# Token statistics, pair chain and first codes placed earlier in a product-key stage

### What does this kernel compute?

```python
def _layernorm(x, axis=-1, eps=1e-05):
    m = jnp.mean(x, axis=axis, keepdims=True)
    v = jnp.var(x, axis=axis, keepdims=True)
    return (x - m) / jnp.sqrt(v + eps)
...
    def _L0_ffn_ref(inputs, gamma, beta, w_q, keys, key_in, key_out):
        x = inputs.reshape(b * n, d)
        mu = jnp.mean(x, axis=0)
        var = jnp.mean(jnp.square(x - mu), axis=0)
        xn = (x - mu) * jax.lax.rsqrt(var + BN_EPS) * gamma + beta
        q = (xn @ w_q.T).reshape(b, n, 2, h, kd).transpose(2, 0, 1, 3, 4)
        sim = jnp.einsum('pbnhd,hkpd->pbnhk', q, keys)
        s, i = jax.lax.top_k(sim, k)
        sx, sy = (s[0], s[1])
        ix, iy = (i[0], i[1])
        all_scores = (sx[..., :, None] + sy[..., None, :]).reshape(b, n, h, k * k)
        all_idx = (ix[..., :, None] * nk + iy[..., None, :]).reshape(b, n, h, k * k)
        scores, pk = jax.lax.top_k(all_scores, k)
        idx = jnp.take_along_axis(all_idx, pk, axis=-1)
        w_down = key_in[idx]
        w_up = key_out[idx]
        o = jnp.einsum('bnd,bnhkd->bnhk', inputs, w_down)
        o = jax.nn.gelu(o, approximate=False) * jax.nn.softmax(scores, axis=-1)
        return jnp.einsum('bnhk,bnhkd->bnd', o, w_up)
```

### What was edited?

Five things move. (1) The token statistics (`TokenNorms`, new) are taken by VectorE inside the last two turns of the chunked attention: pairs 0 to 6 and the variances of tiles 0 to 9 there, pair 7 and the other variances behind the last residual; GpSimd takes the first root there. (2) In the preparation the chain of the pairs comes first; a half of a `fused` job follows each pair on TensorE, and VectorE copies three of the eight pairs and the transposed keys in place of ScalarE. (3) The transposes of `key_in` come after all pairs: seven jobs, then the first tile's similarities, then nine more, whose low parts GpSimd makes from a whole copy in SBUF by ScalarE. (4) The batch norm of the first pair, its first tile's similarities, `choose` and `weigh` run in the preparation. (5) The main loop begins with `activations(0)`; ScalarE and GpSimd split `h_pair` ahead of the batch norm's output. Memory of the choice is allocated earlier, and `inv_sum` and `attnT` of the chunked attention lie in shared memory.

`choose` and `weigh` are the functions of the main loop, moved out of it, with `n` in place of `2 * i + t`.

```diff
+            norms = next_given.norms
+
+            def token_statistics(i, turn, *pairs):
+
+                if isinstance(i, int) and i == turn:
+                    for pair in pairs:
+                        norms.statistics(dve, pair)
+
             for i, _ in pairs_by_two(dve):
                 ln.statistics(dve, i + 2)
+                token_statistics(i, PAIRS - 2, 0)
+                token_statistics(i, PAIRS - 1, 3, 4)
+                if isinstance(i, int) and i == PAIRS - 1:
+                    norms.variances(dve, 0)
                 shift(i, 1)
                 ln.apply(dve, i + 2)
                 normalise(i, 0)
+                token_statistics(i, PAIRS - 2, 1, 2)
+                token_statistics(i, PAIRS - 1, 5)
                 shift(i + 1, 0)
                 add_residual(i, 0)
                 normalise(i, 1)
+                token_statistics(i, PAIRS - 1, 6)
                 empty_values(i)
                 add_residual(i, 1)
+            norms.shifts(dve, 0)
+            for b in range(2):
+                dve.wait_ge(residual[b].sem, residual[b].at(PAIRS - 1, 1))
+            norms.statistics(dve, PAIRS - 1)
+            norms.variances(dve, 1)
...
+class TokenNorms:
+    SPLIT = 10
+    def __init__(self, s, signals, x):
+        self.x = x
+        self.stats, self.mv = s.sb("token_stats", [P, NB, 6]), s.sb("token_mv", [P, NB, 2])
+        self.eps, self.rstd, self.shift_by, self.power = (s.sb(f"token_{n}", [P, NB]) for n in ("eps", "rstd", "shift", "power"))
+        self.spare = s.sb("token_spare", [1, 1])
+        self.links = Chain(signals.sem("token_links"))
+        self.power_set = signals.sem("token_power_set")
+        self.var_ready = signals.sem("token_var_ready")
+        self.rstd_ready = signals.sem("token_rstd_ready")
+        self.shift_ready = signals.sem("token_shift_ready")
+    def tiles(self, part):
+        return slice(0, self.SPLIT) if part == 0 else slice(self.SPLIT, NB)
+    def setup(self, pool):
+        pool.memset(self.power[:, :], -0.5).then_inc(self.power_set, 1)
+        pool.wait_ge(self.power_set, 1)
+    def statistics(self, dve, i):
+        for tile in range(2 * i, 2 * i + 2):
+            self.last = dve.bn_stats(self.stats[:, tile, :], self.x[:, tile, :])
+    def variances(self, dve, part):
+        tiles = self.tiles(part)
+        self.links.link(dve, self.last)
+        dve.memset(self.spare[:, :], 0.0)
+        for tile in range(NB)[tiles]:
+            last = dve.bn_aggr(self.mv[:, tile, :], self.stats[:, tile, :])
+        self.links.link(dve, last)
+        dve.tensor_scalar(self.eps[:, tiles], self.mv[:, tiles, 1], LN_EPS, None, ALU.add).then_inc(self.var_ready, 1)
+    def roots(self, pool, part):
+        tiles = self.tiles(part)
+        pool.wait_ge(self.var_ready, part + 1)
+        pool.tensor_tensor(self.rstd[:, tiles], self.eps[:, tiles], self.power[:, tiles], ALU.pow).then_inc(self.rstd_ready, 1)
+    def shifts(self, dve, part):
+        tiles = self.tiles(part)
+        dve.wait_ge(self.rstd_ready, part + 1)
+        dve.scalar_tensor_tensor(self.shift_by[:, tiles], self.mv[:, tiles, 0], -1.0, self.rstd[:, tiles], ALU.mult, ALU.mult) \
+            .then_inc(self.shift_ready, 1)
+    def apply(self, act, dst, tile):
+        return act.activation(dst, self.x[:, tile, :], ACT.Identity, bias=self.shift_by[:, tile:tile + 1],
+                              scale=self.rstd[:, tile:tile + 1])
...
+        def exponential(act, n):
+            act.wait_ge(weight_in, n + 1)
+            act.activation(weight[:, :, :], weight[:, :, :], ACT.Exp).then_inc(weight_exp, 1)
...
+            JOBS, BY_DVE = 16, range(WHOLE, WHOLE + 5)
+            VECTOR_COPIES = (1, 4, 6)
...
             def _(pool):
-                pool.memset(power[:, :], -0.5).then_inc(power_set, 1)
-                pool.wait_ge(power_set, 1)
-                pool.wait_ge(token_var_ready, 1)
-                pool.tensor_tensor(token_rstd[:, :], token_eps[:, :], power[:, :], ALU.pow).then_inc(token_rstd_ready, 1)
+                norms.roots(pool, 1)
+                pool.iota(ints[:, :], pattern=[[1, P]], base=0, channel_multiplier=0).then_inc(iota_made, 1)
                 pool.wait_ge(bn_var_ready, 1)
-                pool.tensor_tensor(rstd[:, :], var_eps[:, :], power[:, 0:KD], ALU.pow).then_inc(bn_rstd_ready, 1)
+                pool.tensor_tensor(rstd[:, :], var_eps[:, :], norms.power[:, 0:KD], ALU.pow).then_inc(bn_rstd_ready, 1)
+                pool.wait_ge(xb_high, 1)
+                pool.tensor_tensor(xb_first[1][:, :, :], xb[:, :, :], xb_first[0][:, :, :], ALU.subtract).then_inc(xb_low, 1)
+                for n in range(BY_DVE[-1] + 1, JOBS):
+                    pool.wait_ge(in_high, n - WHOLE + 1)
+                    pool.tensor_tensor(in_part(kiT[1], n), in_whole[n % 2][:, :], in_part(kiT[0], n), ALU.subtract) \
+                        .then_inc(in_low, 1)
             @block.tensor
             def _(pe):
                 def turn_in(n):
                     k, r = in_rows(n)
-                    pe.wait_ge(in_done[n % 2], n // 2)
+                    if n - 2 > BY_DVE[-1]:
+                        pe.wait_ge(in_high, n - 2 - WHOLE + 1)
+                    else:
+                        pe.wait_ge(in_done[n % 2], n // 2)
                     for j in range(4):
                         last = pe.transpose(in_bank[n % 2][:, j * P:(j + 1) * P], gel[:, r + j, k * P:(k + 1) * P], ident[:, :])
                     last.then_inc(in_turned[n % 2], 1)
-                def make_fused(n):
+                def turn_pair(i):
+                    pe.wait_ge(applied, i + 1)
+                    pe.wait_ge(pair_copied, max(i - 1, 0))
+                    for k in range(KD):
+                        for b in range(2):
+                            last = pe.transpose(pair_bank[i % 2][:, (2 * k + b) * P:(2 * k + b + 1) * P],
+                                                xn[i % 2][:, b, k * P:(k + 1) * P], ident[:, :])
+                    last.then_inc(pair_turned, 1)
+
+                def make_fused(n, half):
+
                     k, ax = n // 2, n % 2
-                    pe.wait_ge(fused_low, max(n - 1, 0))
-                    for h in range(H):
+                    if half == 0:
+                        pe.wait_ge(fused_low, max(n - 1, 0))
+                    for h in range(H // 2 * half, H // 2 * (half + 1)):
                         last = pe.matmul(key_bank[n % 2][:, h * NK:(h + 1) * NK], wq_nat[:, ax * H + h, k * P:(k + 1) * P],
                                          keysT[:, h, ax, :], start=True, stop=True)
-                    last.then_inc(fused_made, 1)
+                    if half == 1:
+                        last.then_inc(fused_made, 1)
...
-                for n in range(WHOLE):
+                for i in range(PAIRS):
+                    turn_pair(i)
+                    if i == 0:
+                        pe.wait_ge(keys_copied, 2)
+                    make_fused(i // 2, i % 2)
+                for n in range(BY_DVE[-1] + 1):
                     turn_in(n)
-                pe.wait_ge(keys_copied, 2)
-                make_fused(0)
-                make_fused(1)
-                for i in range(PAIRS):
-                    for n in in_jobs(i):
-                        turn_in(n)
-                    if i < 2:
-                        make_fused(2 + i)
-                    pe.wait_ge(applied, i + 1)
-                    pe.wait_ge(pair_copied, max(i - 1, 0))
+                pe.wait_ge(xb_low, 1)
+                pe.wait_ge(fused_low, 4)
+                for ax in range(2):
                     for k in range(KD):
-                        for b in range(2):
-                            last = pe.transpose(pair_bank[i % 2][:, (2 * k + b) * P:(2 * k + b + 1) * P],
-                                                xn[i % 2][:, b, k * P:(k + 1) * P], ident[:, :])
-                    last.then_inc(pair_turned, 1)
+                        last = split_product(pe, first_sim[ax][:, :], [part[:, k, 0:P] for part in xb_first],
+                                             [part[:, k, ax * 512:(ax + 1) * 512] for part in fused], k == 0, k == KD - 1)
+                last.then_inc(sims_ready, 1)
+                for n in range(BY_DVE[-1] + 1, JOBS):
+                    turn_in(n)
+
+            def copy_pair(eng, copy, i):
+                eng.wait_ge(pair_turned, i + 1)
+                if i >= 1:
+                    eng.wait_ge(pair_copied, i)
+                copy(hT[:, :, i * 2 * P:(i + 1) * 2 * P], pair_bank[i % 2][:, :].rearrange("p (k t) -> p k t", k=KD)) \
+                    .then_inc(pair_copied, 1)
             @block.scalar
             def _(act):
-                def copy_pair(i):
-                    act.wait_ge(pair_turned, i + 1)
-                    act.copy(hT[:, :, i * 2 * P:(i + 1) * 2 * P], pair_bank[i % 2][:, :].rearrange("p (k t) -> p k t", k=KD)) \
-                        .then_inc(pair_copied, 1)
-
                 def round_fused(n):
```

(271 more changed lines are left out.)

94 lines of the change are left out of this document (3 added, 91 removed).

### Where does the old version spend its time?

The page is one execution under the profiler, slowest core; times in us unless marked ns, Lnnn a source line. Parts: engine busy times, 40 slices in busy tenths (PEclk is TensorE's granted clock), DMA queues, the critical chain, the costliest instruction groups (busy, mean ns, idle before and its releaser), DMA issues. The chain is left out here.

```text
span 1948.7 us, 44375 instructions
## 1 busy us (share of the span) xinstructions
PE 1814.7 (93%) x17011; PEld 1534.1 (79%) x17011; DVE 1328.3 (68%) x3629; ACT 659.3 (34%) x1523; POOL 267.3 (14%) x200
## 2 busy tenths in 40 slices
PE   5999999689777999999999989988999999999998
PEld 4888778567566888988898867666888888888887
DVE  4656664467658888988988747755765666666564
ACT  2444443344353112311321236635333223233322
POOL 3222223311010000000000057711000000000000
PEclk9999999799968999999999999988999999999999
DMA  4000000222023000000000130000121111112101
GB/s 163 2 1 0 0 0 1 49 65 60 7 74 69 7 0 5 5 5 0 5 5 0 37 88 1 1 23 22 28 34 16 28 20 22 27 16 32 16 1 44
DMA packets 139266, 47.73 MB, mean 24 GB/s; under 512 B 108178, under 2 KB 138418, under 8 KB 139186
## 3 DMA queue, kind: packets, MB, share of 16 engines
q1 hardware_dynamic: 139186, 46.66, 10.6%
HBM read 42.43 MB, written 4.19 MB: 24 GB/s over the span
## 5 line engine op out<-in xcount | busy, mean ns | idle before, releaser
L2932 ACT ACTIVATE m_silu<-m_gate 128x512 f32<-128x512 f32 x136 | 81.5, 599 | 379.4 <-PE m_gate L621 379.4
L3013 DVE TENSOR_TENSOR m_act_up<-m_silu,m_up 128x512 f32<-128x512 f32 x136 | 93.4, 687 | 168.8 <-PE m_up L621 124.9
L2997 DVE SCALAR_TENSOR_TENSOR g_x<-m_y,m_combine,g_x 128x256 f32<-128x256 f32 x272 | 118.9, 480 | 51.9 <-PE m_y L621 50.3
L237 ACT ACTIVATE a_prob<-a_score,a_neg_max 128x128 f32<-128x128 f32 x256 | 90.6, 367 | 162.4 <-DVE a_neg_max L227 162.4
L621 PE MATMUL f_act<-f_hT_pair_high,f_kiT_high 128*128 128x256 f32 x448 | 127.3, 284 | 0.3
L2513 PE MATMUL f_out<-f_ko,f_gel 128*128 128x256 f32 x512 | 124.7, 393 | 2.1 <-issue 1.4
L621 PE MATMUL f_act<-f_hT_pair_low,f_kiT_high 128*128 128x256 f32 x448 | 124.5, 278 | 0.0
L621 PE MATMUL f_act<-f_hT_pair_high,f_kiT_low 128*128 128x256 f32 x448 | 124.0, 277 | 0.0
L2574 ACT ACTIVATE f_gel<-f_act 128x512 f32<-128x512 f32 x128 | 76.7, 599 | 122.4 <-PE f_act L621 102.5
L2513 PE MATMUL f_turn<-f_ko,f_gel 128*128 128x256 f32 x512 | 112.1, 379 | 0.0
L2513 PEld LDWEIGHTS f_out<-f_ko,f_gel 128*128 128x128 f32 x512 | 95.3, 193 | 16.7 <-issue 4.0
(11 more groups left out here) (414 smaller groups left out, 5148.8 us busy)
## 6 DMA issues: line engine op xcount, KB each, us to landing
f_gel<-in_L_ffn_key_in SPq DMA_DIRECT2D x16, 256.0 KB, 4.8
f_ko<-in_L_ffn_key_out SPq DMA_DIRECT2D x2, 2048.0 KB, 19.2
g_shared<-in_ctx SPq DMA_DIRECT2D x8, 256.0 KB, 2.8
fp_wq_nat<-in_L_ffn_w_q SPq DMA_DIRECT2D x8, 256.0 KB, 3.1
h_kept<-fp_hT SPq DMA_DIRECT2D x8, 256.0 KB, 2.6
g_shared<-h_kept SPq DMA_DIRECT2D x8, 256.0 KB, 3.0
g_ctx_next<-in_ctx SPq DMA_DIRECT2D x8, 256.0 KB, 2.7
g_ctx_all<-in_ctx SPq DMA_DIRECT2D x1, 2048.0 KB, 8.6
```

What stands on the lines that cost most here:

```text
L237: last = act.activation(self.prob[:, u % 4, j, :], self.score_bank[u % 2][:, j // 2, (j % 2) * P:(j % 2 + 1) * P], ACT.Exp, bias=self.neg_ ...
L2932: act.activation(silu[:, m, :], gate_bank[m][:, :], ACT.Silu).then_inc(silu_ready[m].sem, 1)
L2997: last = dve.scalar_tensor_tensor(x[:, tile, :], y_bank[n][:, t * D:(t + 1) * D], weight, x[:, tile, :], ALU.mult, ALU.add)
L3013: dve.tensor_tensor(act_up[:, m, :], silu[:, m, :], up_bank[m][:, :], ALU.mult) \
```

### How fast was the old version?

| | |
|---|---|
| time, median of 3 | 1946.6 us (1943.03 to 1951.38) |
| time of the profiled execution, its span | 1950.84 us, 1948.7 us |
| PE (TensorE matmul) busy | 1814.7 us, 93% |
| PEld (TensorE weight load) busy | 1534.1 us, 79% |
| DVE (VectorE) busy | 1328.3 us, 68% |
| ACT (ScalarE) busy | 659.3 us, 34% |
| POOL (GpSimd) busy | 267.3 us, 14% |

### What was predicted before the run?

TensorE was taken to wait for VectorE's first codes, transposed at 599.39 us. The transpose would come 2 us later, against about 1 us from the next activations and 3.5 us of clock: gain 2.5 us, 1944 us, 8 in 10 within 1935 to 1953.

### Faster or slower?

Slower: a run takes 0.6% more time than it did.

The changed kernel took 1961.61 us (median of 9 runs, 1950.23 to 1964.94) against 1949.81 us for the kernel before in 9 runs (1943.03 to 1952.74): a ratio of 1.006, 95% interval 1.0042 to 1.0077. It is slower. The profiled execution took 1962.16 us, its span is 1960.4 us, 11.7 us more than the span before.

A forecast was written before the change was run, and what follows sets the result against it.

The forecast's parts named there:

- The token statistics leave the front, at a price of about 1.8 us ahead of the preparation: Attention's last two VectorE turns: statistics fit their idle time; the last pair adds about 1.8 us, returned by two departing key_in jobs.
- A pair costs TensorE 1.06 and 1.73 us at half clock: Preparation: per pair, 1.06 us of transposes plus half a fused job, 1.73 us, at clock 0.50; eight pairs, 22.3 us.
- two stalls of about 2.4 us: Preparation: fused jobs 2 and 3 wait for low parts that VectorE makes behind its copy and statistics of pairs 4 and 6.
- The pairs end near 566, the batch norm near 569, ScalarE's seven key_in jobs near 574: Preparation: pairs end near 566 instead of 570, batch norm near 569 instead of 574.5; ScalarE rounds seven key_in jobs until about 574.
- batch norm and similarities take about 9 us more: Preparation, behind ScalarE's seven key_in jobs: batch norm and similarities were put at about 9 us, ahead of the choice.
- The choice takes 14.3 us as before: VectorE's choice of the first codes, now in the preparation: priced at its old length, 14.3 us (585.02 to 599.3).
- the way to a slower kernel: Beside the choice: ScalarE's and GpSimd's nine leftover jobs hold back the exponential, preparation 12 us longer, 1958 us; slower: chance 0.08.
- A boundary of 1.9 us and first activations of 2.14 us ahead of the transpose: Between choice and transpose of the codes: a 1.9 us stage boundary and 2.14 us of first activations, hidden before; transpose about 601.
- The next activations reach the full clock about 1 us sooner: Behind the transpose of the codes: the next activations run at the full clock, gaining about 1 us.
- Up to 8 us may come back through the clock in the front: Pairs, jobs or similarities: wherever the clock rises there, up to 8 us come back; 3.5 us were counted.
- From the transpose of the codes on, as before: Main loop behind the transpose: apart from the next activations' 1 us, the prediction stated no change and gave no size.

### Why was the prediction wrong?

The forecast was a small gain, 2.5 us to 1944 us, within 1935 to 1953. The kernel became slower by 0.6% (0.42 to 0.77), 1961.61 us. **The main cause of the outcome is a load that the forecast did not look at.** The 4 MB of `ko`, the output table, are issued where the main loop begins. Before, they were in place near 600.5 us, when TensorE had only just received the first codes; with the choice moved ahead of the main loop they flow beside the activations, and the 256 KB of the second pair's `h_pair` (its transposed tokens), issued 9 us behind them on the same queue, reach ScalarE late. With the second half of `ko` issued behind `h_pair` instead of ahead of it, and all else of the change kept, the kernel took 1952.84 us, 8.8 us less and 0.16% (0.04 to 0.28) over the kernel before. Holding back that load alone in the kernel before cost 0.19% (0.06 to 0.32).

Point by point:

- *The token statistics leave the front, at a price of about 1.8 us ahead of the preparation.* Right: the new tail behind the last residual is 1.6 us (533.87 to 535.48), and the last two turns of the attention took 31.6 us as before.
- *A pair costs TensorE 1.06 and 1.73 us at half clock, with two stalls of about 2.4 us for the low parts of the fused jobs.* Right in kind and size: the rows show 1.06 and 1.81 us, and two stalls of 2.16 us before the third and fourth fused job. The clock did rise once within the pairs, and was at 0.50 again when the first stall ended.
- *The pairs end near 566, the batch norm near 569, ScalarE's seven key_in jobs near 574, and batch norm and similarities take about 9 us more.* All came sooner: the pairs ended at 563.8, the shift was ready at 565.9, ScalarE was done with the jobs at 570.8, and VectorE began the choice 8.7 us behind that, at 579.5.
- *The choice takes 14.3 us as before.* Wrong: 17.95 us. Its place beside GpSimd's nine subtractions was what counted: four VectorE operations, 1.32 us together in the main loop before, took 4.95 us. With those subtractions left out they took 1.32 us again, and the kernel 1957.43 us, 4.2 us less. The forecast named these nine jobs as the way to a slower kernel, but through the exponential, which would come late; the exponential was done at 591.5 and held up nothing.
- *A boundary of 1.9 us and first activations of 2.14 us ahead of the transpose.* Undersized: from the last weights to the first activations 2.75 us, and 3.3 us of activations at half clock until the transpose.
- *The next activations reach the full clock about 1 us sooner.* Right: 1.4 us came back, between the transpose of the codes (4.1 us later) and the first fp32r activation (2.6 us later).
- *Up to 8 us may come back through the clock in the front; 3.5 us of it were counted.* The size came out by luck more than by the clock. Without this term the forecast put the start of the choice near 583, and it came 3.5 us sooner. Of that the pairs show about 1.1 us as clock: one half of a fused job took 1.15 us instead of 1.81, and one pair's transposes 0.60 instead of 1.06.
- *From the transpose of the codes on, as before.* This is the step that failed, a term put at nothing without a reason. It stood behind the sum without a word: the sum ended at the transpose of the codes, as if what follows kept its length. The stretch from the first fp32r activation to the table load for the exponential went from 23.6 to 30.9 us. ScalarE waited 4.64 us for the load, TensorE 4.7 us for ScalarE, and then the granted clock was 0.50 until about 633.9, so that the next 23 matmuls came every 0.213 us instead of every 0.12, 2.1 us more.

With the second half of `ko` behind `h_pair` and without GpSimd's subtractions, the changed kernel took 1949.42 us, the same as the kernel before (a ratio of 0.9995, 0.9986 to 1.0005). So even with both losses out the forecast gain did not appear. In the two profiles without the subtractions, VectorE began the choice 2.6 and 5.3 us earlier than in the kernel before (81.3 and 78.6 us instead of 83.9, counted from the last residual of the attention's sixth turn), but the first fp32r activation came no earlier (103.6 and 102.2 us instead of 101.6). The stage boundary and the uncovered first activations stand between the two: in the kernel before the transpose followed the choice at once, in these it came 6.2 and 6.3 us behind it.

Two rules of the Trainium skill bear on these mechanisms. Its page "DMA: Bandwidth & Descriptors" says, in "Queues, rings and completion order", that each DMA engine takes the descriptors of a queue's ring in their order. The trace agrees: `h_pair`, issued at 609.40, was in place at 626.6 and not before `ko` had drained, where such a load took 3.0 us in the median of eight. Its page "SBUF — State Buffer" says, in "Who interferes with whom", that VectorE and GpSimd share a port pair, and that a VectorE instruction with two SBUF inputs contends with a GpSimd one that reads SBUF, while one with a single SBUF input outside the two-port modes does not. The trace agrees: the sum of 512 elements from two inputs went from 672 to 1630 ns, and the searches for an index, with one input, stayed at 213 to 224 ns. Two of the four slowed operations, a cast (226 to 1172 ns) and a tensor_scalar (196 to 880 ns), have one input too; whether they ran in a two-port mode no run here shows.

What stays open: every version of the changed kernel needed 66.7 to 66.8 us for a later pair in the mean, the two versions of the kernel before 66.4, which makes 2.5 us of the 11.7. The time lies in the stretch of the activations, whose fp32r matmuls took 280 to 282 ns in the median instead of 276 to 279. No run isolates why; the changed layout of memory is a possible cause, and not shown.

### What carries over to other kernels?

Where work is moved out of a phase, ask what that phase was hiding: here TensorE's idle wait for the codes was also the time in which 4 MB flowed, and a small load that a tight sequence needs now queued behind them. Put the bulk load behind the small one, or split it, and read SyncE's rows beside the compute engines' before trusting a sum that ends at the moved work. And price a VectorE operation in its new place by what GpSimd does beside it there, not by its old duration.

### What did the runs show of the hardware that was not expected?

TensorE was busy without a gap from 538 to 548 us in the changed kernel, and from 538 to 554 in the kernel before, and the granted clock stayed at 0.50 (1.2 GHz) throughout; the work was transposes and 64-column matmuls. In the main loop the full clock came back about 5 us after TensorE resumed at 628.88.

```profile
538.00:548.00 10.00, 10.00 (x55) 9.74 (x56) 4.40 (x10) 6.74 (x13) 1.48 (x2) 0.50 0.26 84
```

In the main loop, a wait of 4.7 us thus cost 6.8 us: the idle time and 2.1 us of half clock behind it.
